# Softmax of k over the nodes, once over ten tiles or in blocks of eight and two tiles

## The chip, the cores and the metric

The kernel runs on one core of one Trainium2 chip. The metric is the device time of one execution in microseconds (us); the median of several executions is compared. TensorE does matrix products, VectorE (DVE in the rows) and ScalarE (ACT) do elementwise work, GpSimd (POOL) fills constants, SyncE (SP) starts nearly all transfers.

## The reference

`x` has 1250 nodes of 512 features, and the graph has 21,250 weighted edges. Cut to what matters:

```python
xn = _layernorm(x)
x = x + gnn(xn, edges) + mix(xn)            # gnn: segment_sum((xn @ weight)[src] * edge_weight, dst) + bias

def mix(x):                                 # 8 heads of 64, 32 slices for each head
    x_mid = (x @ W_in + b_in) split into heads
    q, k, v = x_mid @ Wq, x_mid @ Wk, x_mid @ Wv
    q = softmax(q, axis=slices)
    k = softmax(k, axis=nodes)              # over all 1250 nodes
    kv = einsum('bhns,bhnc->bhsc', k, v)
    return einsum('bhns,bhsc->bhnc', q, kv) joined @ W_out + b_out

x = x + ffn(_layernorm(x))                  # gates from a softmax pooling over nodes, the 2 best of 8 experts
```

## The kernel before

The nodes are held as T = 10 tiles of 128. The instructions of each engine are written out by hand in program order, and the engines meet only at semaphores. Each of the eight PSUM banks has a written list of users (`uses`, L218): `wait_free` waits until the user before in the same bank is drained, `wait_filled` until TensorE has filled a bank, `wait_drained` until it has been read out.

**The adjacency matrix.** The edges are turned into a dense 1250 x 1250 matrix in 25 lots of ten five-row blocks, called groups here, numbered 0 to 24. For each group VectorE builds one-hot tiles (`edge_tiles`, L1137, L1141, L1145), TensorE multiplies them (`adj_signal`, 30 small matmuls, L565), ScalarE copies the result to one of two `stage` buffers (`groups`, L805), and SyncE writes the buffer to device memory (L380). Since there are two buffers, the copy of group g waits for the transfer of group g - 2. From group 17 on SyncE also loads finished rows back as `AT` (L388), one piece of 128 rows behind each group's transfer; the first of these loads, behind group 17, is preceded by `wait_filled(sp, ("qk", T - 1))` (L385), because `AT` lies over the weights that the last projection reads. The last two pieces follow all 25 groups (L394). The table `SLOTS` (L67) says at which place of the program which group stands: three in each step t = 3 to 9, then one each in four places behind the loop.

**The loop over tiles, t = 0 to 11.** For tile t TensorE projects `xn` to `support` (L582) and to `qk` (L610, L582), and turns the normalised q of tile t - 2 (`turn_q`, L573). VectorE does the softmax of q (`softmax_q`, `share_q`), takes the rest of `support` (`rest_support`), and keeps a running maximum of k over the tiles (`run_k`, L1182). ScalarE copies k of tile t - 1 to `k_sb` (L879), takes the exponent of q (L880) and copies the turned q (L884). In step 9 the order on VectorE is group 18, `softmax_q(8)`, `rest_support(8)`, group 19, `share_q(7)`, `run_k(7)`, group 20. On ScalarE the copy of k of tile 7 stands behind the copy of group 17, and the copy of k of tile 8 behind that of group 20.

**Behind the loop.** TensorE turns the running maximum of all ten tiles (L620), makes four products `w_vo` (L625) in banks 4 to 7, does group 21, spreads the maximum to all partitions (L629), does group 22, and then multiplies k with `xn` (L638): ten matmuls for each half h of the 256 k columns, with groups 23 and 24 among those of h = 0. VectorE subtracts the maximum from `k_sb` in three parts (L1223), ScalarE takes the exponents (L896), VectorE sums them over the tiles (L1230), TensorE over the nodes (L648), and ScalarE scales each half by the reciprocal sum while it copies it from the bank (L903). `turn_kxn` (L658) turns the two halves, VectorE copies them (L1277), and `mid_t` (L696) follows; from there on come the products with the adjacency matrix (L684 to L686), the second layer norm, the gates and the experts.

Of the kernel before, what the change touches and what calls it, by code (L numbers as in the profile page):

```python
# [13 lines left out]
P = 128  # L14
# [4 lines left out]
def build(nc, x, src, dst, edge_weight, gnn_w, gnn_b, w_in, w_in_turned, b_in, two_q_k, two_v_turned, w_out, b_out,  # L19
# [48 lines left out]
    K_PARTS = [(0, 3), (3, 6), (6, T)]  # L68
# [8 lines left out]
    with ctx:  # L77
# [69 lines left out]
        k_max_t = sb("k_max_t", [P, 2])  # L147
        k_share = sb("k_share", [P, 2])
# [57 lines left out]
        k_part, at = carve(x_t_space, at, P, [D // 2])  # L206
# [3 lines left out]
        def S(name):  # L210
# [12 lines left out]
            XT[:6] + ["covered"] + XT[6:] + ["k_max_t"]  # L223
            + [("x2_t", m) for m in range(0, T, 2)]  + [("expert", i) for i in range(2, 2 * T, 4)],
            ["b_qk_row", "b_qk"] + QT + ["k_max_b"]
            + [("x2_t", m) for m in range(1, T, 2)]  + [("expert", i) for i in range(3, 2 * T, 4)],
            [("w_qk", 0)] + SUP[0::2] + [("w_vo", 0), ("kxn", 0)] + [("out", m) for m in range(0, T, 4)]
            + ["pooled"] + [("hid", i) for i in range(0, 12, 4)],
            [("w_qk", 1)] + SUP[1::2] + [("w_vo", 1), ("kxn", 1), ("z", 0)] + [("out", m) for m in range(1, T, 4)]
            + ["gates"] + [("hid", i) for i in range(1, 12, 4)],  # L230
            [("w_qk", 2)] + QK[0::2] + [("w_vo", 2), "k_sum", ("kxn_t", 0), ("z", 1)]
            + [("out", m) for m in range(2, T, 4)] + ["score_max"] + [("hid", i) for i in range(2, 12, 4)],
            [("w_qk", 3)] + QK[1::2] + [("w_vo", 3), ("kxn_t", 1), "mid_t"] + [("out", m) for m in range(3, T, 4)]
# [254 lines left out]
        def _(pe):  # L488
# [97 lines left out]
            for t in range(T + 2):  # L586
                if t < T:
# [15 lines left out]
                    adj_signal(slot_groups(3 * t + 1))  # L603
                    wait_free(pe, ("qk", t))
# [6 lines left out]
                    project(("qk", t), t, w_qk_hi, w_qk_lo, False)  # L611
                    adj_signal(slot_groups(3 * t + 2))
# [3 lines left out]

            wait_free(pe, "k_max_t")
            pe.wait_ge(S("k_run"), T - 1)
            for h in range(2):
                last = nc.tensor.transpose(pt("k_max_t")[:, P * h:P * h + P], k_run[:, P * h:P * h + P], ident[:])  # L620
            end(last, "k_max_t")
            pe.wait_ge(S("w_out_in"), 16)
            for p in range(C):
                wait_free(pe, ("w_vo", p))
                end(mm(pt(("w_vo", p))[:], two_vt[:], w_out_sb[:, p, :], start=True, stop=True), ("w_vo", p))  # L625
            adj_signal(slot_groups(3 * T))
            wait_free(pe, "k_max_b")
            pe.wait_ge(S("k_diag"), 2)
            end(mm(pt("k_max_b")[:, 0:2 * P], ones[:], k_diag[:].rearrange("p h n -> p (h n)"),  # L629
                   start=True, stop=True), "k_max_b")  # L630
            adj_signal(slot_groups(3 * T + 1))
            for h in range(2):
                wait_free(pe, ("kxn", h))
                for t in range(T):
                    for i, (a, b) in enumerate(K_PARTS):
                        if h == 0 and t == a:
                            pe.wait_ge(S("k_exp"), i + 1)
                    last = mm(pt(("kxn", h))[:], k_sb[:, t, P * h:P * h + P], xn[:, t, :],  # L638
                              start=(t == 0), stop=(t == T - 1))
                    if t == T - 1:  # L640
                        end(last, ("kxn", h))
                    if t % (T // 2) == T // 2 - 1:
                        adj_signal(slot_groups(3 * T + 2 + 2 * h + t // (T // 2)))
                if h == 0:
                    wait_free(pe, "k_sum")
                    pe.wait_ge(S("k_part"), 1)
                    for i in range(2):
                        last = mm(pt("k_sum")[:, i:i + 1], k_part[:, P * i:P * i + P], ones[:, 0:1],  # L648
                                  start=True, stop=True)
                    end(last, "k_sum")  # L650

            def turn_kxn(h):
                wait_drained(pe, ("kxn", h))
# [146 lines left out]
        def _(act):  # L800
# [64 lines left out]
            for t in range(T + 2):  # L865
# [11 lines left out]
                if 1 <= t <= T:  # L877
                    act.wait_ge(S("q_less"), t)
                    cp(k_sb[:, t - 1, :], pt(("qk", t - 1))[:, D // 2:D]).then_inc(drained[turn[("qk", t - 1)][0]], 1)  # L879
                    nc.scalar.activation(q_buf[:, (t - 1) % 4, :], q_buf[:, (t - 1) % 4, :], ACT.Exp  # L880
                                         ).then_inc(S("q_exp"), 1)
                if t >= 2:
                    wait_filled(act, ("q_t", t - 2))
                    cp(q_t[:, :, P * (t - 2):P * (t - 1)],  # L884
                       pt(("q_t", t - 2))[:, 0:2 * P].rearrange("p (h n) -> p h n", h=2)
                       ).then_inc(drained[turn[("q_t", t - 2)][0]], 1)
            for p in range(C):
# [3 lines left out]
            for i, (a, b) in enumerate(K_PARTS):  # L891
                if b < T:
                    act.wait_ge(S("k_less"), i + 1)
                else:
                    wait_drained(act, "k_max_b")
                nc.scalar.activation(k_sb[:, a:b, :], k_sb[:, a:b, :], ACT.Exp).then_inc(S("k_exp"), 1)  # L896
            for h in range(2):
                for k in range(2):
                    groups(3 * T + 2 + 2 * h + k)
                if h == 0:  # L900
                    wait_drained(act, "k_sum")
# [603 lines left out]
```

## Time and profile before

| what | value |
|---|---|
| median of 3 runs | 347.65 us (346.13 to 349.01) |
| the profiled execution | 349.86 us |
| its span, first to last instruction | 348.1 us |
| TensorE busy | 297.4 us (85%) |
| VectorE busy | 230.0 us (66%) |
| ScalarE busy | 136.1 us (39%) |
| mean granted TensorE clock | 0.941 |

The span is the profiled execution without 1.8 us that lie around it. A granted clock of 1.00 is 2.4 GHz, one of 0.50 is 1.2 GHz. Busy times of engines overlap, so they don't add up to the span.

### The profile page before, as it was taken

Reading aid. Unit: us, or ns where it says so; the run is one execution under the profiler, and the core shown is the slowest. Engines: PE = TensorE matmul, PEld = TensorE weight load, DVE = VectorE, ACT = ScalarE, POOL = GpSimd, SP = SyncE. Lnnn points to the kernel's source line nnn. Section 1 sums busy time; section 2 is a strip of 40 time slices with the busy share of each in tenths; the row PEclk is TensorE's granted clock in tenths of the full one; section 3 lists DMA queues with packets and bytes.
Section 4 is the critical chain, followed back from the end, with each engine's and each line's share of the span. In section 5 each row is a group of like instructions: output and inputs, shape, how many; then the busy total and the mean of one; then the engine's idle time right before and its main releaser. Section 6 shows DMA issues by size and latency. Waiting matters only on the chain.

```text
span 348.1 us, 5428 instructions
## 1 busy us (share of the span) xinstructions
PE 297.4 (85%) x2091; PEld 225.3 (65%) x2091; DVE 230.0 (66%) x479; ACT 136.1 (39%) x245; POOL 13.9 (4%) x32
## 2 busy tenths in 40 slices
PE   0999979699989538998989999999972299999994
PEld 0967668578867314456658888888851278876763
DVE  5899999699989356904255667777757315425665
ACT  0545223224433035214142226666645138653432
POOL 4170000000000001000000000000000000000000
PEclk9999989989999858999999999999996569999999
DMA  7980014435553594998500000000000350001122
GB/s 249 376 248 7 0 31 80 67 59 64 84 84 63 122 204 85 207 169 251 217 2 0 0 3 0 0 0 3 0 0 0 126 177 0 2 0 60 61 92 84
DMA packets 44173, 28.54 MB, mean 82 GB/s; under 512 B 34622, under 2 KB 36307, under 8 KB 44147
## 3 DMA queue, kind: packets, MB, share of 16 engines
q1 hardware_dynamic: 42323, 26.62, 31.1%
q10 hardware_dynamic: 1344, 1.18, 1.1%
q0 software_dynamic: 480, 0.39, 0.5%
q8 instruction: 17, 0.28, 0.4%
q14 instruction: 9, 0.07, 0.1%
HBM read 19.37 MB, written 8.81 MB: 81 GB/s over the span
## 4 chain that ended last, share of the span: by engine, by line
PE 66%; DVE 15%; DMA 9%; ACT 5%; issue 3%; SPq 1%; DVEq 0%; ACTq 0%
PE bank L771 9%; PE bank L794 8%; DMA adjacency<-stage 7%; PE bank L582 7%; PE bank L684 7%; PE bank L686 7%; PE bank L685 7%; PE bank L638 5%; PE bank L565 4%; PE bank L625 2%; DVE stats L1029 2%; PE bank L733 1%; PE bank L717 1%; PE bank L734 1%; PE bank L732 1%
## 5 line engine op out<-in xcount | busy, mean ns | idle before, releaser
L684 PE MATMUL bank<-sup_hi,a_hi 128*128 128x512 f32 x100 | 40.2, 402 | 0.5 <-DVE a_lo L1288 0.5
L686 PE MATMUL bank<-sup_hi,a_lo 128*128 128x512 f32 x100 | 39.6, 396 | 0.0
L685 PE MATMUL bank<-sup_lo,a_hi 128*128 128x512 f32 x100 | 39.5, 395 | 0.0
L805 ACT COPY stage<-bank 125x500 f32<-125x500 f32 x25 | 14.5, 579 | 54.7 <-DMA adjacency<-stage 28.3
L565 PEld LDWEIGHTS bank<-hot_space 128*128 128x128 bf16 x750 | 21.6, 97 | 12.9 <-issue 12.8
L565 PE MATMUL bank<-hot_space 128*128 128x50 bf16 x750 | 23.6, 185 | 6.5 <-DVE hot_space L1145 6.5
L1145 DVE TENSOR_TENSOR hot_space<-hot_space,wgt_b 128x1500 bf16<-128x1500 bf16 x25 | 23.3, 932 | 0.0
L684 PEld LDWEIGHTS bank<-sup_hi,a_hi 128*128 128x128 f32 x100 | 18.8, 188 | 5.0 <-issue 0.9
L686 PEld LDWEIGHTS bank<-sup_hi,a_lo 128*128 128x128 f32 x100 | 18.8, 188 | 4.5
L685 PEld LDWEIGHTS bank<-sup_lo,a_hi 128*128 128x128 f32 x100 | 18.8, 188 | 4.1
L1141 DVE TENSOR_TENSOR hot_space<-key_h,iota_h 128x1280 bf16<-128x1280 f16 x25 | 20.4, 817 | 0.0
L935 ACT ACTIVATE spread<-moments,eps 128x1 f32<-128x1 f32 x10 | 2.9, 294 | 41.7 <-DVE moments L1353 41.7
L638 PE MATMUL bank<-xn,x_space 128*128 128x512 f32 x40 | 17.9, 598 | 1.6 <-ACT x_space L896 1.6
L771 PE MATMUL bank<-x_hi,w_hi 128*128 128x512 f32 (+1 forms) x48 | 12.3, 380 | 6.0 <-ACT w_hi L955 6.0
L1428 DVE TENSOR_TENSOR hid_lo<-hid,hid_hi 128x512 fp32r<-128x512 f32 (+1 forms) x12 | 7.2, 603 | 13.9 <-ACT hid_hi L973 13.9
L1455 DVE TENSOR_TENSOR pre<-bank,e_b 128x512 f32<-128x512 f32 x10 | 6.9, 692 | 11.4 <-PE bank L794 11.4
L1288 DVE TENSOR_TENSOR a_lo<-adj_space,a_hi 128x1280 fp32r<-128x1280 f32 x9 | 13.3, 1483 | 1.6 <-ACT a_hi L915 1.5
L573 PE MATMUL bank<-ident,q_buf 128*128 128x128 f32 x20 | 4.7, 319 | 10.7 <-DVE q_buf L1173 10.7
L638 PEld LDWEIGHTS bank<-xn,x_space 128*128 128x128 f32 x40 | 7.4, 190 | 9.8 <-issue 9.8
L794 PE MATMUL bank<-w_hi,hid_hi 128*128 128x512 f32 x40 | 13.6, 422 | 0.0
L771 PEld LDWEIGHTS bank<-x_hi,w_hi 128*128 128x128 f32 x48 | 8.6, 200 | 7.4 <-issue 6.1
L582 PE MATMUL bank<-w_gnn_hi,x_t_hi 128*128 128x512 f32 x40 | 13.0, 449 | 0.0
(254 smaller groups left out, 639.2 us busy)
## 6 DMA issues: line engine op xcount, KB each, us to landing
adj_space<-adjacency SPq DMA_DIRECT2D x9, 625.0 KB, 7.5
adjacency<-stage SPq DMA_DIRECT2D x25, 218.8 KB
x_sb<-in_x SPq DMA_DIRECT2D x10, 256.0 KB, 7.9
out_y<-x_a SPq DMA_DIRECT2D x7, 256.0 KB
w_in_t<-in_w_in_turned ACTq DMA_DIRECT2D x1, 1024.0 KB, 8.2
adj_space<-in_L_gnn_weight SPq DMA_DIRECT2D x4, 256.0 KB, 7.8
adj_space<-in_L_mix_W_out SPq DMA_DIRECT2D x1, 1024.0 KB, 7.6
w_in_sb<-in_L_mix_W_in SPq DMA_DIRECT2D x1, 1024.0 KB, 10.8
```

The costliest lines, as they stand in the source:

```text
L565: last = mm(pt(("adj", g))[:, SPAN * i:SPAN * (i + 1)], hot_row[:, g % RING, i], hot_col[:, g % RING, k, i], start=(k == 0), stop=(k == 2))
L582: last = mm(pt(use)[:], x_part[:, c, :], w_part[:, c, :], start=(first and i == c == 0), stop=(i == 2 and c == C - 1))
L638: last = mm(pt(("kxn", h))[:], k_sb[:, t, P * h:P * h + P], xn[:, t, :], start=(t == 0), stop=(t == T - 1))
L684: mm(pt(("out", m))[:], hi, sup_hi[:, k, :], start=(k == 0), stop=False)
L685: mm(pt(("out", m))[:], hi, sup_lo[:, k, :], start=False, stop=False)
L686: mm(pt(("out", m))[:], lo, sup_hi[:, k, :], start=False, stop=False)
L771: last = mm(pt(("hid", i))[:, 0:n1 - n0], w[:, e, half, c, :], x2[:, c, n0:n1], start=(w is w1_hi and x2 is x2_hi and c == 0), stop=(w is ...
L794: last = mm(pt(use)[:], a[:, HC * e + c, P * m:P * m + P], w[:, e, c, :], start=(e == 0 and a is hid_hi and w is w2_hi and c == 0), stop=( ...
L805: cp(out_ap, in_ap).then_inc(drained[turn[use][0]], 1)
L1141: tt(hot_row[:, slot].rearrange("p q (n two) -> p q n two", two=2), key_h[:, tiles].unsqueeze(2).to_broadcast([P, Q, P // 2, 2]), key_pair ...
L1145: tt(hot_col[:, slot].rearrange("p k q (n two) -> p k q n two", two=2), hot_place[:, g % 2].rearrange("p q (n two) -> p q n two", two=2).u ...
L1288: tt(a_lo[m % 2][:], AT[:, :, P * m:P * m + P], a_hi[m % 2][:].bitcast(F32), ALU.subtract).then_inc(S("a_lo"), 1)
```

## The change

The ten tiles of k are split into block 0 (tiles 0 to 7) and block 1 (tiles 8 and 9), and each block gets its own maximum, exponents and sums. The maximum of block 0 is turned and spread within step 9 of the loop, before k of tiles 8 and 9 has been copied, and the products of block 0 with `xn` start from its exponents alone. The blocks' sums and products are joined at the end: `k_fade` is the exponent of each block's maximum less the common one, `k_share` is that divided by the whole sum; ScalarE copies the product of block 0 scaled by its share, and VectorE adds the product of block 1 times its own (`scalar_tensor_tensor`). The loop ends with t = 9; what steps 10 and 11 did stands behind it in another order. In step 9 `run_k(7)` moves ahead of group 18 on VectorE. The four `w_vo` products use banks 4 and 5 twice, in place of banks 4 to 7. The diff, cut to the parts that the text speaks of, first TensorE's, then ScalarE's, then VectorE's:

```diff
-    K_PARTS = [(0, 3), (3, 6), (6, T)]
+    K_BLOCKS = [(0, T - 2), (T - 2, T)]
+    K_PARTS = [(0, (T - 2) // 2), ((T - 2) // 2, T - 2), (T - 2, T)]
...
-            for t in range(T + 2):
+            for t in range(T):
...
                     project(("support", t), t, w_gnn_hi, w_gnn_lo, True)
                     adj_signal(slot_groups(3 * t + 1))
+                    if t == T - 1:
+                        turn_top(0)
                     wait_free(pe, ("qk", t))
...
                     project(("qk", t), t, w_qk_hi, w_qk_lo, False)
+                    if t == T - 1:
+                        spread_top(0)
                     adj_signal(slot_groups(3 * t + 2))
                 if t >= 2:
                     turn_q(t - 2)
...
             for p in range(C):
                 wait_free(pe, ("w_vo", p))
                 end(mm(pt(("w_vo", p))[:], two_vt[:], w_out_sb[:, p, :], start=True, stop=True), ("w_vo", p))
...
+            product(0, 0, 0)
             adj_signal(slot_groups(3 * T))
+            product(0, 0, 1)
+            turn_q(T - 2)
+            turn_top(1)
             adj_signal(slot_groups(3 * T + 1))
+            product(0, 1, 0)
+            spread_top(1)
+            adj_signal(slot_groups(3 * T + 2))
+            product(0, 1, 1)
+            adj_signal(slot_groups(3 * T + 3))
+            turn_q(T - 1)
+            wait_free(pe, "k_sum")
+            pe.wait_ge(S("k_part"), 2)
+            for i in range(2):
+                for h in range(2):
+                    last = mm(pt("k_sum")[:, 2 * i + h:2 * i + h + 1], k_part[:, i, P * h:P * h + P], ones[:, 0:1],
+                              start=True, stop=True)
+            end(last, "k_sum")
             for h in range(2):
+                product(1, h)
...
+            for t in range(T):
...
+                if t >= 1:
+                    take_qk(t - 1)
+                if t >= 2:
+                    take_q(t - 2)
+            for p in range(2):
+                drain(("w_vo", p), w_vo[:, p, :], pt(("w_vo", p))[:])
+            exp_k(0)
+            for p in range(2, C):
+                drain(("w_vo", p), w_vo[:, p, :], pt(("w_vo", p))[:])
+            exp_k(1)
+            take_qk(T - 1)
             groups(3 * T)
+            take_q(T - 2)
             groups(3 * T + 1)
+            exp_k(2)
...
+            for t in range(T):
...
+                if t == T - 1:
+                    run_k(t - 2)
                 if t < T:
                     edge_tiles(slot_groups(3 * t))
...
+                if t == T - 1:
+                    top_of(0)
+                    rest_support(t)
...
+            less_top(0)
+            softmax_q(T - 1)
+            share_q(T - 2)
+            edge_tiles(slot_groups(3 * T))
             run_k(T - 1)
+            edge_tiles(slot_groups(3 * T + 1))
+            top_of(1)
+            share_q(T - 1)
...
+            edge_tiles(slot_groups(3 * T + 2))
+            less_top(1)
+            edge_tiles(slot_groups(3 * T + 3))
+            for i, (a, b) in enumerate(K_BLOCKS):
+                v.wait_ge(S("k_exp"), 2 + i)
+                tr(k_part[:, i, :], k_sb[:, a:b, :].rearrange("p t n -> p n t"), AX.X, ALU.add
+                   ).then_inc(S("k_part"), 1)
...
+            for h in range(2):
+                wait_filled(v, ("kxn", 1, h))
+                wait_drained(v, ("kxn", 0, h))
+                nc.vector.scalar_tensor_tensor(out=kxn[:, h, :], in0=pt(("kxn", 1, h))[:], scalar=k_share[:, 1, h:h + 1],
+                                               in1=kxn[:, h, :], op0=ALU.mult, op1=ALU.add
+                                               ).then_inc(drained[turn[("kxn", 1, h)][0]], 1)
```

Where the order moves, first on VectorE at the start of step 9, before the change. The row L1145 is the end of group 17, the three rows behind it are group 18, and `drained7` is the bank that held qk of tile 7:

```order
L1145 TENSOR_TENSOR hot_space<-hot_space,wgt_b 128x1500 [waits hot_place]
L1137 TENSOR_TENSOR hot_space<-place_h,iota_h 128x500 [waits filled0]
L1141 TENSOR_TENSOR hot_space<-key_h,iota_h 128x1280
L1145 TENSOR_TENSOR hot_space<-hot_space,wgt_b 128x1500 [waits hot_place]
L1158 TENSOR_REDUCE q_red<-bank 128x8 [waits filled3,filled6]
L1159 TENSOR_TENSOR q_buf<-bank,q_red 128x256 [waits v_link]
```

And the same place with the change, where the lines have other numbers (L1190 is the end of group 17):

```order
L1190 TENSOR_TENSOR hot_space<-hot_space,wgt_b 128x1500 [waits hot_place]
L1231 TENSOR_TENSOR k_run<-k_run,x_space 128x256 [waits k_run,drained7]
L1182 TENSOR_TENSOR hot_space<-place_h,iota_h 128x500 [waits filled0]
L1186 TENSOR_TENSOR hot_space<-key_h,iota_h 128x1280
L1190 TENSOR_TENSOR hot_space<-hot_space,wgt_b 128x1500 [waits hot_place]
L1203 TENSOR_REDUCE q_red<-bank 128x8 [waits filled3,filled6]
```

The maximum with k of tile 7, which stood behind group 19, now stands ahead of group 18, with its wait for ScalarE's copy of k.

Then on TensorE behind group 20, before the change: three tiles of q, the running maximum, and the four `w_vo` products in four banks:

```order
L573 MATMUL bank<-ident,q_buf 128x128 [waits q_ready,drained3]
L573 MATMUL bank<-ident,q_buf 128x128
L573 MATMUL bank<-ident,q_buf 128x128 [waits q_ready,drained3]
L573 MATMUL bank<-ident,q_buf 128x128
L620 MATMUL bank<-ident,k_run 128x128 [waits k_run,drained2]
L620 MATMUL bank<-ident,k_run 128x128
L625 MATMUL bank<-adj_space,two_vt 128x512 [waits drained4,w_out_in]
L625 MATMUL bank<-adj_space,two_vt 128x512 [waits drained5]
L625 MATMUL bank<-adj_space,two_vt 128x512 [waits drained6]
L625 MATMUL bank<-adj_space,two_vt 128x512 [waits drained7]
```

And with the change, from q of tile 7 (L581) to the first products of k with `xn` (L658):

```order
L581 MATMUL bank<-ident,q_buf 128x128 [waits q_ready,drained3]
L581 MATMUL bank<-ident,q_buf 128x128
L649 MATMUL bank<-adj_space,two_vt 128x512 [waits drained4,w_out_in]
L649 MATMUL bank<-adj_space,two_vt 128x512 [waits drained5]
L649 MATMUL bank<-adj_space,two_vt 128x512 [waits drained4]
L649 MATMUL bank<-adj_space,two_vt 128x512 [waits drained5]
L658 MATMUL bank<-xn,x_space 128x512 [waits drained4,k_exp]
L658 MATMUL bank<-xn,x_space 128x512 [waits k_exp] x3
```

Two of the `w_vo` products now stand ahead of everything that needs q of tile 8, and the third waits until ScalarE has drained the first.

Last, TensorE at the end of the products before the change, from group 24 on:

```order
L565 MATMUL bank<-hot_space 128x50 [waits hot_ready,drained0]
L565 MATMUL bank<-hot_space 128x50 x29
L648 MATMUL bank<-ones,x_t_space 128x1 [waits k_part,drained6]
L648 MATMUL bank<-ones,x_t_space 128x1
L638 MATMUL bank<-xn,x_space 128x512 [waits drained5]
L638 MATMUL bank<-xn,x_space 128x512 x9
```

And with the change:

```order
L573 MATMUL bank<-hot_space 128x50 x29
L581 MATMUL bank<-ident,q_buf 128x128 [waits q_ready,drained3]
L581 MATMUL bank<-ident,q_buf 128x128
L679 MATMUL bank<-ones,x_t_space 128x1 [waits k_part,drained3]
L679 MATMUL bank<-ones,x_t_space 128x1 x3
L658 MATMUL bank<-xn,x_space 128x512 [waits drained6,k_exp]
L658 MATMUL bank<-xn,x_space 128x512 [waits k_exp]
L658 MATMUL bank<-xn,x_space 128x512 [waits drained7,k_exp]
L658 MATMUL bank<-xn,x_space 128x512 [waits k_exp]
L691 MATMUL bank<-ident,x_space 128x128 [waits drained6]
```

Behind the sums there were ten products, and now there are four.

## Rows read from the trace of the kernel before

**Rows 1.** The chain that ended last, 113 to 165 us: start, length, what.

```profile
113.59 2.96 PE bank L582 x12
...
116.56 0.34 SPq L388
...
117.43 7.14 DMA adjacency<-stage
...
124.59 0.58 ACT stage L805
...
149.66 8.71 PE bank L638 x20
...
161.04 3.81 PE bank L696 x32
```

**Rows 2.** TensorE in order of time: start, length, what, idle before and its releaser.

```profile
108.65 0.91 PE L565 MATMUL bank<-hot_space 128*128 128x50 bf16 x30 [0.72 <-DVE hot_space L1145]
...
127.05 0.66 PE L573 MATMUL bank<-ident,q_buf 128*128 128x128 f32 x2 [9.48 <-DVE q_buf L1173]
...
135.83 0.68 PE L629 MATMUL bank<-x_t_space,ones 128*128 128x256 f32 x2
...
138.81 4.53 PE L638 MATMUL bank<-xn,x_space 128*128 128x512 f32 x10 [1.56 <-ACT x_space L896]
...
149.07 0.58 PE L648 MATMUL bank<-ones,x_t_space 128*128 128x1 f32 x4
```

**Rows 3.** VectorE in order of time, 106 to 148 us and one row near the end.

```profile
106.51 0.41 DVE L1137 TENSOR_TENSOR hot_space<-place_h,iota_h 128x500 bf16<-128x500 f16 x1
...
108.43 0.41 DVE L1158 TENSOR_REDUCE q_red<-bank 128x8 f32<-128x256 f32 x1
...
112.75 0.42 DVE L1182 TENSOR_TENSOR k_run<-k_run,x_space 128x256 f32<-128x256 f32 x1
...
136.54 2.95 DVE L1223 TENSOR_TENSOR x_space<-x_space,bank 128x768 f32<-128x768 f32 x3 [2.88 <-PE bank L629]
...
143.24 4.55 DVE L1230 TENSOR_REDUCE x_t_space<-x_space 128x256 f32<-128x2560 f32 x1
...
342.45 0.75 DVE L1441 SCALAR_TENSOR_TENSOR x_b<-post,gate_b,x_b 128x512 f32<-128x512 f32 x1
```

**Rows 4.** ScalarE in order of time, 108 to 164 us.

```profile
108.24 0.38 ACT L879 COPY x_space<-bank 128x256 f32<-128x256 f32 x1
...
125.89 0.40 ACT L879 COPY x_space<-bank 128x256 f32<-128x256 f32 x1
...
131.54 0.59 ACT L805 COPY w_vo<-bank 128x512 f32<-128x512 f32 x1 [2.06 <-PE bank L625]
...
158.39 0.69 ACT L903 ACTIVATE x_space<-bank,k_share 128x512 f32<-128x512 f32 x1 [7.80 <-PE bank L638]
...
163.68 0.30 ACT L911 CAST a_hi<-adj_space 128x128 fp32r<-128x128 f32 x1 [1.72 <-DMA adj_space<-adjacency]
```

**Rows 5.** The chain again: a group, transposes and a projection, in step 4.

```profile
56.17 0.75 PE bank L565 x30
...
57.39 2.79 PE bank L582 x12
```

**Rows 6.** The same work in step 5, TensorE in order of time, then from the chain.

```profile
68.16 0.97 PE L565 MATMUL bank<-hot_space 128*128 128x50 bf16 x30 [2.66 <-DVE hot_space L1145]
...
70.06 3.83 PE bank L582 x12
```

**Rows 7.** Windows of 1 us: busy of PE, PEld, DVE, ACT, POOL; PEclk; DMA.

```profile
69.00:70.00 1.00, 1.00 (x9) 1.00 (x6) 1.00 (x3) 0.58 (x1) 0.00 (x0) 0.50 0.04 2
120.00:121.00 1.00, 0.00 (x0) 0.00 (x0) 0.00 (x0) 0.00 (x0) 0.00 (x0) 0.52 1.45 269
133.00:134.00 1.00, 1.00 (x3) 0.53 (x2) 0.66 (x1) 0.59 (x1) 0.00 (x0) 0.65 0.19 75
138.00:139.00 1.00, 0.19 (x1) 0.22 (x2) 1.00 (x2) 1.00 (x2) 0.00 (x0) 1.00 0.88 165
```

More of the change, by code:

```diff
@@ L584, in project, with turn_top, spread_top @@
                 end(last, use)
-            for t in range(T + 2):
+            def turn_top(i):
+                wait_free(pe, f"k_top{i}")
+                if i == 0:
+                    pe.wait_ge(S("k_run"), K_BLOCKS[0][1] - 1)
+                else:
+                    pe.wait_ge(S("k_last"), 1)
+                best = k_run if i == 0 else k_last
+                for h in range(2):
+                    last = nc.tensor.transpose(pt(f"k_top{i}")[:, P * h:P * h + P], best[:, P * h:P * h + P], ident[:])
+                end(last, f"k_top{i}")
+            def spread_top(i):
+                wait_free(pe, f"k_all{i}")
+                pe.wait_ge(S("k_diag"), 2 * i + 2)
+                end(mm(pt(f"k_all{i}")[:, 0:2 * P], ones[:], k_diag[:].rearrange("p h n -> p (h n)"),
+                       start=True, stop=True), f"k_all{i}")
+            for t in range(T):
                 if t < T:
@@ L614, in _ @@
                     turn_q(t - 2)
[L617 to L621, printed above, removed]
             pe.wait_ge(S("w_out_in"), 16)
@@ L625, in _, with product @@
                 end(mm(pt(("w_vo", p))[:], two_vt[:], w_out_sb[:, p, :], start=True, stop=True), ("w_vo", p))
+            def product(block, h, half=None):
+                a, b = K_BLOCKS[block] if half is None else K_PARTS[half]
+                for t in range(a, b):
+                    pe.wait_ge(S("k_exp"), [i for i, (_, end_) in enumerate(K_PARTS) if t < end_][0] + 1)
+                    if t == K_BLOCKS[block][0]:
+                        wait_free(pe, ("kxn", block, h))
+                    last = mm(pt(("kxn", block, h))[:], k_sb[:, t, P * h:P * h + P], xn[:, t, :],
+                              start=(t == K_BLOCKS[block][0]), stop=(t == K_BLOCKS[block][1] - 1))
+                if b == K_BLOCKS[block][1]:
+                    end(last, ("kxn", block, h))
@@ L626, in _ @@
+            product(0, 0, 0)
             adj_signal(slot_groups(3 * T))
[L627 to L630, printed above, removed]
+            product(0, 0, 1)
+            turn_q(T - 2)
+            turn_top(1)
             adj_signal(slot_groups(3 * T + 1))
-            for h in range(2):
[L633 to L650, printed above, removed]
@@ L889, in _ @@
             groups(3 * T)
+            take_q(T - 2)
             groups(3 * T + 1)
[L891 to L896, printed above, removed]
-            for h in range(2):
[L898 to L901, printed above, removed]
-                wait_filled(act, ("kxn", h))
-                nc.scalar.activation(kxn[:, h, :], pt(("kxn", h))[:], ACT.Copy, scale=k_share[:, h:h + 1]
-                                     ).then_inc(drained[turn[("kxn", h)][0]], 1)
+            exp_k(2)
@@ new lines, in _ @@
+            groups(3 * T + 2)
+            act.wait_ge(S("k_gap"), 1)
+            nc.scalar.activation(k_fade[:], k_fade[:], ACT.Exp).then_inc(S("k_fade"), 1)
+            groups(3 * T + 3)
+            take_q(T - 1)
+            act.wait_ge(S("k_share"), 1)
+            for h in range(2):
+                wait_filled(act, ("kxn", 0, h))
+                nc.scalar.activation(kxn[:, h, :], pt(("kxn", 0, h))[:], ACT.Copy, scale=k_share[:, 0, h:h + 1]
+                                     ).then_inc(drained[turn[("kxn", 0, h)][0]], 1)
```

105 lines of the change are left out of this document (61 added, 44 removed).

## The prediction

> **What bounds the kernel now.** I read the chain that ended last first, then TensorE, VectorE and ScalarE in order of time around its longest wait, then windows of 1 us for the granted clock. Over most of the span the chain lies on TensorE, but not at 117 us. There it leaves TensorE for a SyncE issue at 116.56 and a transfer of 7.14 us, which ends in ScalarE's copy of group 20 at 124.59 [rows 1]. TensorE stands idle for 9.48 us, until 127.05 [rows 2]. The reason is in the code: the load behind group 17 waits for the last projection `qk(9)`, the transfer of group 18 is queued behind that load, and group 20 waits for the buffer. ScalarE works in order, so k and q of tile 8 come later still. I call the start of that copy Z; it is 124.59 now. From Z to `mid_t` at 161.04 it takes 36.45 us [rows 1], nearly all of it TensorE's work and short waits. What follows `mid_t` is not touched and takes on whatever `mid_t` gains or loses. So there are two questions: when is Z, and how long is it from Z to `mid_t`?
>
> **Ahead of Z.** Z hangs on the end of `qk(9)`: a later end moves the issue, the transfer and the copy by as much. Three things that the change does stand ahead of it.
>
> 1. On VectorE `run_k(7)` now precedes group 18. It needs k of tile 7, which ScalarE copies at 108.24 for 0.38 us, so until 108.62 [rows 4]; that copy follows the copy of group 17, and the change does not move it. The operation takes 0.42, so the tiles of group 18 start at 109.04 instead of 106.51: 2.53 us late [rows 3]. All that is queued on VectorE is late by the same. TensorE starts group 18 at once when its tiles are there (it waited 0.72 for them already [rows 2]), so its idle time becomes 0.72 + 2.53 = 3.25 us. Nothing covers it: the projection of tile 9 stands behind group 18.
> 2. `turn_top(0)` puts two transposes ahead of `qk(9)`. Two took 0.66 at 1.2 GHz [rows 2], so I take half, 0.33.
> 3. The clock. After an idle time of 2.66 us the granted clock fell to half (0.50 in the window at 69), and a group, four transposes and a projection took from 68.16 to 73.89 = 5.73 us; the same at full clock took from 56.17 to 60.18 = 4.01 [rows 5 to 7]. The difference is 1.72. After an idle time of 1.56 the clock stayed at 1.00 at 138 [rows 2, 7]. 3.25 is nearer to the first row, so I take 1.7; the bounds are 0 and 1.7.
>
> The Trainium skill (TensorE: Matmul & The Clock Gate, "What's actually happening") calls half speed the default, which activity lifts. By that rule a wait put on TensorE costs its own length and a slow stretch behind it, which speaks against the change, and the trace agrees: a wait of 2.66 us was followed by a projection of 3.83 in place of 2.79 [rows 5, 6]. Without the slow stretch the sum below would be 1.7 lower.
>
> Sum: 2.53 + 0.33 + 1.7 = 4.56 us. Spreading the maximum (`spread_top(0)`), subtracting it, and the two first `w_vo` products lie behind `qk(9)` and ahead of Z, in the old wait, and cost nothing. So the wait itself does not go: TensorE finishes those two products some 4 us after `qk(9)` and stands again, since the third needs its bank drained by ScalarE, which is held by the copy of group 20.
>
> **From Z to `mid_t`.** Now 36.45 us. With the change, step by step:
>
> - ScalarE after Z: the copy of group 20, k, exponent and q. The row that now stands next starts at 125.89, so 1.30 after Z [rows 4]; there the first `w_vo` copy stands, 0.59 [rows 4]. TensorE goes on at Z + 1.9. The exponents of block 0 (four tiles at a time) come while it works on the last two `w_vo` products.
> - TensorE's work up to the place of the sums: two `w_vo` products and 16 with block 0, at 0.88 each (ten took 8.71 [rows 1]; a `w_vo` product has the same shape) = 15.8; four groups at 0.75 [rows 5] = 3.0; six transposes for q and the second maximum = 1.0; `spread_top(1)` at most 0.68 [rows 2], I take 0.5. Together 20.3.
> - The clock: it fell at 120 and came back at about 133.7 [rows 7]. The first `w_vo` product ended at 131.5, when its copy starts [rows 4]; with the transposes ahead of it TensorE worked from about 129 on, so 4.6 us at half, 2.3 lost. The new wait is about 6 us, so I put in the same 2.3. The sums' place is reached at Z + 24.5.
> - The sums wait for VectorE. Its last steps follow `spread_top(1)`, which ends 5.3 us ahead of that place (two groups, four products, two transposes), at Z + 19.2. Then subtraction of two tiles, 2.95 / 5 = 0.59; tiles of group 24, 108.43 - 106.51 = 1.92; the sum over tiles, 4.55 in all, now in two parts [rows 3]. That is 7.06, so Z + 26.3: TensorE waits 1.8 us. This is the new wait. Behind it are queued the four products of block 1. Since 1.8 is nearer to 1.56 than to 2.66, I leave the clock at full.
> - Four sums in place of two: twice 0.45 (0.58 less the overlap of the next matmul [rows 2]) = 0.9. Four products: 3.5. Products end at Z + 30.7.
> - Joining. Before, from the end of the products at 158.37 [rows 1] to `mid_t` it took 2.67, of which ScalarE's scaling is 0.69 [rows 4]. In its place stands VectorE's multiply and add, which the trace shows only with both inputs in SBUF, 0.75 [rows 3]. From below the bound is the scaling row of 0.69 and from above twice 0.75; I take 0.75, the same operation on the same size. Two transposes of the first half now wait for it as well: 0.33. So 2.67 - 0.69 + 0.75 + 0.33 = 3.06. The scaling of block 0 and four VectorE operations on a few numbers (each at most the 0.42 of a 128x256 operation) lie beside the 3.5 us of products; without that cover they would cost up to 2.4.
>
> `mid_t` starts at Z + 33.8, which is 2.65 us less than 36.45. It gains from the two `w_vo` products in the old wait and from the wait of 1.56 for exponents that goes, and gives part back at the sums. The adjacency transfers keep their distance from Z: group 24 ends near Z + 24, and its copy stood at about Z + 24.7 before. The last rows came at 163.68, Z + 39.1 [rows 4]; TensorE wants them after `mid_t` (3.81 [rows 1]) and nine of ten steps of about 0.7, Z + 43.9, so some 4 us are left.
>
> **Sum.** 4.56 - 2.65 = +1.9 us. The profiled execution of 349.86 would become 351.8. It stands 2.2 above the median of 347.65, within the spread of the runs, so I put the difference on the median: 349.55, say 349.6 us, 0.5% more. About 1%, 3.5 us, is what a measurement of this kernel can tell from no change.
>
> **Rivals.**
>
> A. The clock does not fall at group 18. For it: an idle time of 2.66 dropped it once, one of 1.56 did not, and 3.25 here is a little wait between busy stretches like both. Against it: it is longer than the one that did. Then 4.56 - 1.7 - 2.65 = +0.2: 347.9 us.
>
> B. Z does not move, because group 18 is not what `qk(9)` waits for, or the copy of tile 7 comes ahead of the tiles of group 18 in other executions. For it: SyncE issues, not TensorE, end the wait. Against: in the chain the twelve matmuls of `qk(9)` end at 116.55 and the issue stands at 116.56 [rows 1]. Then 0.33 - 2.65 = -2.3: 345.3 us. With a shorter slow stretch behind Z as well, up to 2.3 more: 343.
>
> C. Slower: the new wait at the sums, 1.8 us, halves the clock. It decides from the point where an idle time counts as the 2.66 did and not as the 1.56. Then the four products, the sums and the transposes run in a slow stretch like the one at 69, which cost 1.7: +3.6, 351.2 us. A slower sum over tiles (two short reductions in place of one long) would push the wait to that side.
>
> **How the numbers follow.** Forecast 0.45, A 0.27, B 0.10, C 0.13, and 0.05 for what I don't see (0.03 slower, 0.02 faster). The range from 346.0 to 352.0 leaves out most of B below, and above it C where terms that I have as bounds come out at their upper ends (the 1.5 of the join, the 2.4 without cover). Slower by over 1% (above 351.1): 0.03, about half of C and 0.13 of the forecast's 0.45, together 0.22. Faster by over 1% (below 344.2): 0.02 and about half of B, 0.07. The same: 0.71.
>
> **What would show it.** In the trace with the change VectorE should stand idle about 2 us ahead of `run_k(7)`, and group 18 should start on TensorE near 111.2 with an idle time of some 3.2 us; PEclk in the windows from 111 to 115 decides between the forecast and A. `qk(9)` should end between 119.4 and 121.1, Z be 127.5 to 129.2, and a wait of 5 to 7 us stand between the second and the third `w_vo` product. TensorE should wait 1 to 2.5 us for the sums, and `mid_t` start about 34 us after Z. I am wrong if group 18 starts before 109, if `mid_t` follows Z in over 36 or under 31.5 us, or if anything behind `mid_t` waits for the last rows of the adjacency.

## The result, and the profile after

| | before | with the change |
|---|---|---|
| median | 347.71 us (346.13 to 349.01) | 355.44 us (353.02 to 357.64) |
| the profiled execution | 349.86 us | 355.51 us |
| its span | 348.1 us | 353.8 us |
| mean granted TensorE clock | 0.941 | 0.927 |

The ratio is 1.021, 95% interval 1.0149 to 1.0271: slower, by more than the range of the prediction allowed (346.0 to 352.0 us). The span is cut below at the points that the prediction uses: `turn_q(6)`, the two transposes of q ahead of group 18 on TensorE; the end of `qk(9)`; Z, ScalarE's copy of group 20; and `mid_t`.

| stretch | before | predicted | after |
|---|---|---|---|
| start to `turn_q(6)` | 107.5 | 107.5 | 108.2 |
| to SyncE's issue behind `qk(9)` | 9.04 | 13.60 | 14.52 |
| to Z | 8.03 | 8.03 | 7.64 |
| Z to `mid_t` | 36.45 | 33.80 | 37.31 |
| `mid_t` to the end | 187.1 | 187.1 | 186.1 |

Two stretches missed, by 0.9 and 3.5 us; the 37.31 is also over the 36 that the prediction named as a sign of being wrong. Disturbed executions are left out of all ratios here, but the profiles of e3 and e9 below are of such, so of those two single stretches are used and not the span. The other three (0.7 longer, 0.4 and 1.0 shorter) I take as what executions differ by: the start up to `turn_q(6)`, which no run below edits, took from 106.2 to 113.1 us in them.

The chain that ended last, with the change (start, length, what). It answers to [rows 1]:

```profile
113.25 5.05 PE bank L590 x12
...
119.75 2.98 PE bank L590 x12
...
122.75 0.34 SPq L396
...
123.61 6.76 DMA adjacency<-stage
...
130.39 0.58 ACT stage L838
...
136.14 4.60 PE bank L658 x8
...
152.94 4.27 DVE x_t_space L1299 x2
...
157.35 1.02 PE bank L679 x8
158.38 5.25 PE bank L658 x8
...
164.46 0.44 PE bank L691 x2
164.90 0.92 issue
165.82 0.42 PE bank L691 x2
```

The reader is to see three things. The chain has the same shape as before up to Z, only later: projection, SyncE issue, transfer, copy. It leaves TensorE a second time ahead of the last products, for VectorE's sums over tiles (L1299), where before those products followed on TensorE without a stop (149.66, ten of them). And four products of block 1 (L658 x8, two matmuls each) take 5.25 us; four of block 0 take 3.52 at full clock, and 4.60 right behind the long wait (136.14).

TensorE in order of time (start, length, engine, line, what, in brackets the idle time before and who ended it), with the change; it answers to [rows 2]:

```profile
108.23 0.42 PE L581 MATMUL bank<-ident,q_buf 128*128 128x128 f32 x2
111.85 1.41 PE L573 MATMUL bank<-hot_space 128*128 128x50 bf16 x30 [3.20 <-DVE hot_space L1190]
...
132.36 3.78 PE L649 MATMUL bank<-adj_space,two_vt 128*128 128x512 f32 x4 [6.47 <-ACT w_vo L838]
...
157.35 1.02 PE L679 MATMUL bank<-ones,x_t_space 128*128 128x1 f32 x8 [1.91 <-DVE x_t_space L1299]
...
164.46 0.44 PE L691 MATMUL bank<-ident,x_space 128*128 128x128 f32 x2 [0.63 <-DVE x_space L1314]
165.82 0.63 PE L691 MATMUL bank<-ident,x_space 128*128 128x128 f32 x4 [0.92 <-issue]
167.70 3.81 PE L729 MATMUL bank<-x_space,w_in_sb 128*128 128x128 f32 x32 [1.25 <-DVE x_space L1359]
```

The wait of 9.48 is now one of 6.47, and three small ones have come: 3.20 ahead of group 18, 1.91 ahead of the sums, and 0.92 between the two turns, which ends in "issue", not on an engine.

VectorE in order of time, against [rows 3]:

```profile
109.36 0.42 DVE L1231 TENSOR_TENSOR k_run<-k_run,x_space 128x256 f32<-128x256 f32 x1 [3.04 <-ACT x_space L900]
...
152.94 4.26 DVE L1299 TENSOR_REDUCE x_t_space<-x_space 128x256 f32<-128x2048 f32 x2
...
163.65 0.75 DVE L1314 SCALAR_TENSOR_TENSOR x_space<-bank,k_share,x_space 128x512 f32<-128x512 f32 x1 [1.36 <-PE bank L658]
```

`run_k(7)` waits for ScalarE's copy of k of tile 7, as foretold. The sum in two parts takes 4.26 (4.55 in one). The multiply and add out of a bank takes the 0.75 that the row with both inputs in SBUF had.

Windows of 1 us with the change (columns as in [rows 7]; the number behind the POOL column is PEclk):

```profile
112.00:113.00 1.00, 1.00 (x29) 1.00 (x27) 0.96 (x3) 0.00 (x0) 0.00 (x0) 0.50 0.00 0
117.00:118.00 1.00, 1.00 (x4) 0.66 (x2) 0.00 (x0) 0.00 (x0) 0.00 (x0) 0.56 0.00 0
118.00:119.00 1.00, 1.00 (x33) 0.86 (x32) 0.00 (x0) 0.58 (x1) 0.00 (x0) 1.00 0.00 0
...
137.00:138.00 1.00, 1.00 (x2) 0.46 (x2) 0.00 (x0) 1.00 (x3) 0.83 (x1) 0.50 0.47 145
139.00:140.00 1.00, 1.00 (x4) 0.43 (x3) 1.00 (x3) 0.00 (x0) 0.00 (x0) 1.00 0.00 0
...
157.00:158.00 1.00, 0.65 (x6) 0.68 (x7) 0.21 (x1) 0.00 (x0) 0.00 (x0) 1.00 0.77 239
159.00:160.00 1.00, 1.00 (x2) 0.34 (x2) 0.16 (x1) 0.80 (x2) 0.00 (x0) 0.50 1.08 180
161.00:162.00 1.00, 1.00 (x2) 0.34 (x1) 0.46 (x1) 0.00 (x0) 0.00 (x0) 0.50 0.76 246
163.00:164.00 1.00, 0.83 (x4) 0.28 (x2) 0.35 (x1) 0.00 (x0) 0.00 (x0) 1.00 0.67 155
```

TensorE's clock is at half through group 18 and the projection of `support` behind it, again through the end of the `w_vo` products and the first of block 0, and again during the products of block 1. The Trainium skill (TensorE: Matmul & The Clock Gate, "What's actually happening") has half speed as the state that TensorE falls back to unless activity holds it off. The wait of 1.91 and the 0.50 that begins in the window at 159 agree, so the 1.91 did not go the way of the wait of 1.56 at 138.81 before [rows 2, 7], after which the clock stayed.

Last, the branch on missing edges, which stands between the two turns in TensorE's program (operation, count, durations in ns, first and last start). Before, at L668:

```profile
L668 PEldq TENSOR_LOAD <-missing_i x1: 489/489/489, 152.3 to 152.3; - x1
```

With the change, its load (L701) and its compare (L702):

```profile
L701 PEldq TENSOR_LOAD <-missing_i x1: 493/493/493, 164.6 to 164.6; - x1
...
L702 PEldq COMPARE_BRANCH  x1: 220/220/220, 165.4 to 165.4; - x1
```

Before, TensorE's sequencer loaded the number at 152.3, while the products ran until 158.37, so it cost nothing. With the change it loads at 164.6, right behind the transposes of the first half that waited until 164.46, and the 0.92 of "issue" follows. The Trainium skill (Perfetto Trace Analysis, "Tensor Engine Instruction (MATMUL, LD_WEIGHTS)") has the sequencer ready for the next instruction as soon as it has pushed one into the wait queue, ahead of the point at which that one's semaphores are satisfied. The row at 164.6 does not agree, since the load followed two transposes whose wait ended at 164.46. The row at 152.3 does not test it: there the last wait ahead of the load was for ScalarE's copy of the first half, done at 150.59.

### The profile page after: what moved, and what is told of

It reads as the page before. It is cut to its first block, busy times and chain, and to the rows that moved or that the text cites. A ratio compares the mean times of both kernels' runs of the same rounds, so it can differ in the third digit from the quotient of the medians.

```text
span 353.8 us, 5462 instructions
## 1 busy us (share of the span) xinstructions
PE 303.5 (86%) x2099; PEld 229.5 (65%) x2099; DVE 233.1 (66%) x489; ACT 135.5 (38%) x246; POOL 13.9 (4%) x32
## 4 chain that ended last, share of the span: by engine, by line
PE 71%; DVE 14%; DMA 7%; ACT 4%; issue 3%; SPq 1%; DVEq 0%; ACTq 0%
PE bank L590 13%; PE bank L804 8%; PE bank L827 8%; PE bank L717 7%; PE bank L718 7%; PE bank L719 7%; PE bank L658 5%; DMA adjacency<-stage 5%; PE bank L573 4%; DVE hot_space L1190 1%; DVE x_t_space L1299 1%; PE bank L515 1%; PE bank L767 1%; PE bank L765 1%; PE bank L766 1%
## 5 line engine op out<-in xcount | busy, mean ns | idle before, releaser
L1190 DVE TENSOR_TENSOR hot_space<-hot_space,wgt_b 128x1500 bf16<-128x1500 bf16 x25 | 23.3, 934 | 0.0
L658 PE MATMUL bank<-xn,x_space 128*128 128x512 f32 x40 | 21.2, 680 | 0.0
L919 ACT CAST sup_hi<-bank 128x512 fp32r<-128x512 f32 x10 | 5.9, 585 | 24.9 <-PE bank L590 24.9
L658 PEld LDWEIGHTS bank<-xn,x_space 128*128 128x128 f32 x40 | 8.4, 218 | 10.1 <-issue 10.1
L590 PE MATMUL bank<-w_gnn_hi,x_t_hi 128*128 128x512 f32 x40 | 14.5, 493 | 0.0
```

Of the source, the lines that this page charges most:

```text
L590: last = mm(pt(use)[:], x_part[:, c, :], w_part[:, c, :], start=(first and i == c == 0), stop=(i == 2 and c == C - 1))
L658: last = mm(pt(("kxn", block, h))[:], k_sb[:, t, P * h:P * h + P], xn[:, t, :], start=(t == K_BLOCKS[block][0]), stop=(t == K_BLOCKS[block ...
L1190: tt(hot_col[:, slot].rearrange("p k q (n two) -> p k q n two", two=2), hot_place[:, g % 2].rearrange("p q (n two) -> p q n two", two=2).u ...
```

## The experiments

The theory after the result: (a) `run_k(7)` ahead of group 18 costs its wait and a slow stretch behind it; (b) the wait at the sums costs itself and a slow stretch; (c) the branch behind the first turn costs 0.9; (d) without these the blocks give what was predicted from Z on. The main rival to each is that other work takes up the time, so that undoing it gives nothing. Ratios are to the kernel before, timed beside each on the same chip.

**e1: `run_k(7)` behind group 18 again.** The changed kernel, and on VectorE `run_k(7)` behind group 18 and `rest_support(8)`. That is still ahead of group 19, behind which it stood in the kernel before:

```diff
-                if t == T - 1:
-                    run_k(t - 2)
                 if t < T:
                     edge_tiles(slot_groups(3 * t))
...
                     rest_support(t - 1)
+                if t == T - 1:
+                    run_k(t - 2)
```

> Only the place of run_k(7) on VectorE differs from the changed kernel: it stands behind group 18 and the rest of support of tile 8, no longer ahead of group 18. Theory (the wait ahead of group 18 and the slow clock behind it): TensorE's idle time ahead of group 18 falls from 3.20 us to under 1, the clock stays at 1.00 there, the copy of group 20 comes 4.5 to 5.5 us earlier, and the time falls from 355.4 to about 350.5 us. Rival (what is lost is lost behind that copy, and the wait was covered by the transfer): the copy of group 20 stays within 1 us of where it was and the time within 1.5 us of 355.4.

Ratio 1.0067 (1.0022 to 1.0112). From `turn_q(6)` to the issue it takes 8.41 us in place of 14.52, and group 18 no longer waits. TensorE in order of time, from the sums on:

```profile
148.82 1.34 PE L679 MATMUL bank<-ones,x_t_space 128*128 128x1 f32 x8 [1.91 <-DVE x_t_space L1299]
150.03 6.74 PE L658 MATMUL bank<-xn,x_space 128*128 128x512 f32 x8
...
160.99 6.40 PE L729 MATMUL bank<-x_space,w_in_sb 128*128 128x128 f32 x32 [1.25 <-DVE x_space L1359]
```

Here the wait of the same 1.91 cost more: the block-1 products took 6.74 in this view (5.38 in the changed kernel) and `mid_t` 6.40 in place of 3.81. So (a) holds in its place, and part of what it gave was lost again to the clock in this execution.

**e2: the same move alone, in the kernel before.**

```diff
+                if t == T - 1:
+                    run_k(t - 2)
                 if t < T:
                     edge_tiles(slot_groups(3 * t))
...
-                if 3 <= t <= T:
+                if 3 <= t <= T and t != T - 1:
                     run_k(t - 2)
```

> The kernel before, with one move alone: run_k(7) ahead of group 18 on VectorE. Theory: an idle time of about 3 us on TensorE ahead of group 18, half the clock behind it, the copy of group 20 some 4.5 to 5.5 us later, and 352.5 us in place of 347.7. Rival A (the wait costs its own length and no slow stretch): about 350.2 us. Rival B (the transfer covers it): within 1 us of 347.7.

Ratio 1.0152 (1.0097 to 1.0207), or 5.3 us of 350.07. TensorE in order of time, group 18:

```profile
110.17 1.41 PE L565 MATMUL bank<-hot_space 128*128 128x50 bf16 x30 [3.44 <-DVE hot_space L1145]
```

Idle time and slow group as in the changed kernel, and 14.21 us from `turn_q(6)` to the issue. This one moved operation makes up most of what the change lost; nothing else of the change is in this kernel. The rival without a slow stretch, 350.2 us for 347.7 or 1.007, lies outside the interval.

**e3: the sum over the tiles of block 0 earlier.** The changed kernel, where `part_of(i)` is the body of the old loop:

```diff
             edge_tiles(slot_groups(3 * T + 1))
+            part_of(0)
             top_of(1)
...
             edge_tiles(slot_groups(3 * T + 3))
-            for i, (a, b) in enumerate(K_BLOCKS):
-                v.wait_ge(S("k_exp"), 2 + i)
-                tr(k_part[:, i, :], k_sb[:, a:b, :].rearrange("p t n -> p n t"), AX.X, ALU.add
-                   ).then_inc(S("k_part"), 1)
+            part_of(1)
```

> The changed kernel, with the sum over tiles of block 0 on VectorE ahead of top_of(1), where VectorE stood idle for 4.74 us, and only the sum of block 1 in its old place. Theory (the wait at the sums costs its 1.9 us and the slow stretch behind it 1.75): TensorE waits under 0.5 us for the sums, the products of block 1 take 3.5 us in place of 5.25, and the time falls by 3.6 to about 351.8 us. Rival (the slow stretch has another cause than this wait): the products still take over 5 us, and the time falls by 1.9 at most, to 353.5 or more.

Ratio 1.0095 (1.0048 to 1.0142). The chain from the sums on:

```profile
159.79 1.05 PE bank L679 x8
160.85 3.56 PE bank L658 x8
...
168.49 5.44 PE bank L729 x32
```

The wait is 0.74, where under 0.5 was expected: it now ends with ScalarE's copy of q, no longer with VectorE's sum. The products run at full clock, and Z to `mid_t` takes 34.11 in place of 37.31. Of these 3.2 us 2.9 are at the sums (1.17 of wait and 1.69 of products) and 0.4 in a shorter slow stretch behind Z, so (b) holds; e7 shows the same wait and products. `mid_t` itself ran slow in this execution.

**e4: the branch ahead of both turns.** The changed kernel, with `turn_kxn(0)` moved behind the branch:

```diff
-            turn_kxn(0)
-
             pe.wait_ge(S("missing_known"), 1)
...
+            turn_kxn(0)
             turn_kxn(1)
```

> The changed kernel, with the branch on the count of missing edges on TensorE ahead of the first turn_kxn, in place of between the two. Theory (the transposes' wait holds the branch back, and its 1.2 us come behind the join): the idle time of 0.92 us ahead of the last transposes goes, mid_t starts 0.8 to 1.1 us closer to the end of the products, and the time falls by about 0.9 to 354.5 us. Rival (the idle time is the wait for the bank): no change in that distance, 355.4 us.

Ratio 1.0138 (1.0073 to 1.0203). The chain:

```profile
160.76 5.25 PE bank L658 x8
...
166.84 0.67 PE bank L691 x4
...
169.16 3.81 PE bank L728 x32
```

From the end of the products (166.01) to `mid_t` it takes 3.15 us, against 4.07 (163.63 to 167.70) in the changed kernel and 3.06 predicted. The 0.92 is the branch's, so (c) holds in the trace. In the time it is too small to be told from the changed kernel, since the intervals overlap.

**e5 and e6: TensorE kept busy in the waits.** Both are the changed kernel with matmuls into banks that are free and written over later; they leave nothing out. e5 puts twelve ahead of group 18, e6 two, of another shape, ahead of the sums:

```diff
+                    if t == T - 1:
+                        wait_drained(pe, ("x_t", t))
+                        wait_free(pe, ("support", t))
+                        for c in range(12):
+                            mm(pt(("support", t))[:], x_t_hi[:, t % 2, c % C, :], w_gnn_hi[:, c % C, :], start=True, stop=True)
                     adj_signal(slot_groups(3 * t))
...
+            wait_free(pe, ("kxn", 1, 0))
+            for c in range(2):
+                mm(pt(("kxn", 1, 0))[:], k_sb[:, 0, 0:P], xn[:, 0, :], start=True, stop=True)
             wait_free(pe, "k_sum")
```

> The changed kernel, with twelve more matmuls of the form of the projection (2.8 us at full clock) on TensorE ahead of group 18, in the wait of 3.20 us; their result is written over at once, so nothing is left out. The wait of VectorE stays as it is. Theory (wait and slow clock are two costs): group 18 starts no earlier, the clock stays at 1.00 behind it, from group 18's start to the end of qk(9) it takes 8.2 us in place of 10.9, and the time falls by 2.7, a ratio to the kernel before of about 1.013 in place of 1.021. Rival (the slow stretch is not made by this idle time): the 10.9 us stay, and the ratio too.

> The changed kernel, with two more products (1.75 us at full clock) on TensorE ahead of the sums, in the wait of 1.91 us; their result is written over at once. Theory (this wait makes the slow stretch behind it): the four products of block 1 take 3.5 us in place of 5.25, the time falls by 1.75, a ratio of about 1.016. Rival (the slow stretch comes from elsewhere): they still take over 5 us, and the ratio stays at 1.021.

e5: ratio 1.0153 (1.0088 to 1.0219). TensorE in order of time:

```profile
111.06 2.99 PE L625 MATMUL bank<-w_gnn_hi,x_t_hi 128*128 128x512 f32 x12
114.61 0.92 PE L573 MATMUL bank<-hot_space 128*128 128x50 bf16 x30 [0.56 <-DVE hot_space L1195]
```

The group starts no earlier against `turn_q(6)` (3.72 behind it, 3.62 in the changed kernel), but it runs at full clock, and `support` behind it takes 2.82 in the chain (5.05 above), and `turn_q(6)` to the issue falls from 14.52 to 11.89. So of the 5.48 us by which this stretch grew, 2.6 are the clock, 0.26 the two transposes of `turn_top(0)`, and the rest the wait. At the sums this execution had a longer slow stretch (products 6.61 in the chain), so the ratio shows none of it.

e6: ratio 1.0088 (1.0010 to 1.0166). TensorE in order of time:

```profile
157.01 1.02 PE L682 MATMUL bank<-ones,x_t_space 128*128 128x1 f32 x8 [0.23 <-DVE x_t_space L1302]
157.90 3.68 PE L658 MATMUL bank<-xn,x_space 128*128 128x512 f32 x8
...
165.66 5.19 PE L732 MATMUL bank<-x_space,w_in_sb 128*128 128x128 f32 x32 [1.25 <-DVE x_space L1362]
```

With TensorE busy, the sums come 2.36 after the last `turn_q` (2.33 in the changed kernel), and the products are back at 3.68. So it is the idle time that slows the products and not what they read. But `mid_t`, behind the three short waits of the join, took 5.19. Whether the added matmuls brought that slow stretch on is not shown: e1 and e3 have a slow `mid_t` without them.

**e7: e1, e3 and e4 together.**

> The changed kernel with three moves together: run_k(7) behind group 18, the sum over tiles of block 0 ahead of top_of(1), the branch ahead of the first turn_kxn. Theory (the three costs add up: 5.5 ahead of the copy of group 20, 3.2 at the sums, 0.9 at the join): mid_t starts 33 to 33.5 us behind that copy, and the time is 3 to 4 us under that of the kernel before, a ratio of 0.988 to 0.992. Rival (another wait takes their place): a ratio over 0.996.

Ratio 0.9928 (0.9869 to 0.9986). TensorE in order of time:

```profile
128.98 3.78 PE L649 MATMUL bank<-adj_space,two_vt 128*128 128x512 f32 x4 [6.48 <-ACT w_vo L837]
...
153.55 3.68 PE L658 MATMUL bank<-xn,x_space 128*128 128x512 f32 x8
...
160.39 3.81 PE L728 MATMUL bank<-x_space,w_in_sb 128*128 128x128 f32 x32 [1.44 <-DVE x_space L1362]
```

`turn_q(6)` to the issue takes 8.44, Z to `mid_t` 33.37. So (d) holds: the three costs taken away, the blocks are worth 0.7%, and the changed kernel's loss lies in these three places. The ratio came out just above the 0.988 to 0.992 that was expected and below the rival's 0.996, which its interval does not exclude; that no other wait took their place is read from the trace. The wait of 6.48 is still there.

**e8, e9 and e11: the first load of finished rows behind group 18's transfer.** That load waits for `qk(9)` and held the transfer behind it up. Only SyncE is edited, in e7's kernel (e8), in the kernel before (e9) and in the changed one (e11):

```diff
-                k = early_row(g)
-                if k is not None:
+                ks = [] if early_row(g) in (None, 0) else [0, 1] if early_row(g) == 1 else [early_row(g)]
+                for k in ks:
```

> As the kernel with the three moves, and on SyncE the first load of finished rows, which waits for qk(9), stands behind the transfer of group 18, together with the second load, in place of behind that of group 17. Theory (the long wait on TensorE is the transfer of group 18 queued behind that load): group 18's transfer starts 3 to 5 us ahead of the end of qk(9), the copy of group 20 follows its own matmuls within 3 us, TensorE's wait ahead of the third w_vo product falls from about 7 us to under 3, and the ratio to the kernel before falls by 0.015 to 0.025 more. Rival (the transfers then are the bound at the end, or group 19's transfer is as late): the gain ahead of mid_t is given back, in waits of TensorE on the last rows behind mid_t or ahead of group 21, and the ratio stays within 0.005 of the one with the three moves.

> The kernel before, with one move alone: on SyncE the first load of finished rows stands behind the transfer of group 18, together with the second. Theory (the wait of 9.5 us on TensorE is this queue's, and the blocks only filled a part of it): the wait falls to under 2 us, the copy of group 20 comes about 7 us earlier, the slow stretch behind it goes, and the ratio to the kernel before is 0.970 to 0.980, within 0.008 of the one of the kernel with blocks, the three moves and the later load (0.969). Rival (without blocks the exponents then hold TensorE for longer): a ratio of 0.985 or more.

> The changed kernel with the later load alone, without the three moves. Theory (the three costs stand for themselves): the copy of group 20 follows its own matmuls, the idle times ahead of group 18 and at the sums stay, and the ratio lies between 0.985 and 0.997, some 0.02 above that of the kernel that has the three moves too. Rival (the three costs only counted because the transfer stood in the way): a ratio of 0.975 or less.

| kernel | ratio | interval | TensorE's wait behind group 20 | Z to `mid_t` |
|---|---|---|---|---|
| e8 (e7's) | 0.9691 | 0.9640 to 0.9742 | none | 30.95 |
| e9 (before) | 0.9784 | 0.9727 to 0.9841 | 3.00 and 0.95 | 37.70 |
| e11 (changed) | 0.9845 | 0.9795 to 0.9895 | none | 34.87 |

ScalarE in order of time in e8, where Z now follows the group's own matmuls:

```profile
120.32 0.58 ACT L837 COPY stage<-bank 125x500 f32<-125x500 f32 x1 [2.47 <-PE bank L573]
```

And TensorE in e8, where the four `w_vo` products stand together:

```profile
120.32 3.95 PE L649 MATMUL bank<-adj_space,two_vt 128*128 128x512 f32 x8
```

The old wait was worth 2.2% by itself (e9), with the softmax as it was. TensorE's wait in e9 was 3.0, where under 2 was expected:

```profile
123.10 0.41 PE L573 MATMUL bank<-ident,q_buf 128*128 128x128 f32 x2 [3.00 <-DVE q_buf L1173]
```

Between e9 and e8 lies 0.9%, on two chips and with intervals that overlap, so what the blocks with their three repairs add to e9 is not settled. e8 is 3.1% faster than the kernel before, the fastest here. e11 gained 3.2% of the kernel on e10, and came out just below its expected 0.985 to 0.997; its interval excludes the rival's 0.975, so the three costs stand without the long wait too.

**e10: the changed kernel again,** timed beside e9 and e11.

> The changed kernel once more, unaltered, beside the others of this call: a ratio to the kernel before of about 1.02, idle times of TensorE of 3.2 us ahead of group 18 and 1.9 at the sums, and slow stretches behind both.

Ratio 1.0168 (1.0114 to 1.0222). Waits of 3.21 ahead of group 18 and 1.91 ahead of the sums: the same places, the same lengths.

## Why the prediction was wrong

The places were the foreseen ones, but at the sums the clock fell where the prediction left it at full, and two slow stretches and the join were too small in its sum. All of these went to one side.

- **"2.53 us late" for `run_k(7)`: right.** TensorE idled 3.20 against 3.25, and VectorE 3.04 where about 2 was foretold. e2 and e1 show that this line costs it, alone or within the change. Two transposes for `turn_top(0)`: 0.26, taken at 0.33.
- **"So I take 1.7; the bounds are 0 and 1.7": mis-sized.** Group 18 and `support` took 6.45 (111.85 to 118.30), 2.7 more than the 3.74 of before, which end with this row of the chain:

```profile
109.56 2.82 PE bank L582 x12
```

The row from step 5 was one slow stretch, and I made its cost an upper bound. One sample of how long a slow stretch lasts bounds nothing: behind the same wait of 3.2 the extra was 2.7 in e4 and e10 as well, but 1.6 in e3 and 1.2 in e11. e5, with TensorE busy, gave 2.6 back. This is 1.0 us of the miss. Rival A, no fall at all, is out.
- **Z moves with the end of `qk(9)`: right.** The transfer was 0.4 shorter, as transfers vary. Rival B is out.
- **"The same 2.3" for the slow stretch behind Z: 0.8 too little.** TensorE went on 1.97 after Z, near the 1.9 predicted, but the clock stayed at half to past 138: the two `w_vo` products and the first products of block 0 took 3.78 and 4.60, where full clock would have been about 1.76 and 3.52, so 3.1 was lost. In other executions the same two steps lost from 2.2 (e1, e5) to 3.2 (e4), so 2.3 was at the low end.
- **"TensorE waits 1.8 us" at the sums: right at 1.91. "Since 1.8 is nearer to 1.56 than to 2.66, I leave the clock at full": the step that failed.** The clock fell to half behind this wait, and the products took 5.25 in place of 3.5, and rival C, which had 0.13, happened. e3, e6 and e7 take the wait away and have 3.56, 3.56 and 3.56 in the chain; e1, e4, e5, e10 and e11 keep it and have 5.25 to 6.61. Two waits of before with different outcomes gave no threshold, and nearness to one of them was no reason to give rival C only 0.13.
- **The join of 3.06: 4.07.** Multiply and add came at 0.75, as taken. The branch between the turns was left out of the sum because it cost nothing before, where the sequencer did it beside the products. Once the first turn waits for VectorE it stands on the path: 0.92, which e4 takes away.

By these steps: 1.9 predicted, and 1.0 + 0.8 + 0.1 (sums 1.02 for 0.9) + 1.75 + 1.0 of misses, less 0.4 for the transfer and 0.4 for steps of little weight and the stretches that nothing changed, make 5.7 to 5.8. The span grew by 5.7. The ratios, 1.021 and in e10 1.0168, stand for 7 and 6 us, and the medians above lie 7.7 apart. The profiled execution before stood 2.2 above its median and the one with the change at its own, so about 2 of these 7.7 us are in neither trace's steps. e7's 33.37 from Z to `mid_t` is near the 33.8, but partly by chance: its wait at the sums is 0.73 where 1.8 was put in, and behind Z it lost 2.9 to the clock where 2.3 was.

Still open: which idle times end in a slow clock, and for how long. The trace gives the same wait of 1.25 ahead of `mid_t` with `mid_t` at 3.81 (changed), 5.19 (e6) and 6.40 (e1). So a wait's own length doesn't settle it, and no run here tells what else does.

## What to carry to other kernels

When an instruction is moved ahead in a queue, look up when its input is ready: one early `run_k` of 0.42 us made VectorE wait 3 us and everything on TensorE with it, and the half clock added 1.2 to 2.7 us to the 2.5 of the delay. A new wait of TensorE like the 1.91 us here should be priced with a slow stretch behind it, of a length that one sample does not bound. Better is to move work of another engine ahead until the wait is gone (e3). Filling it with matmuls that nobody needs kept the products fast (e6), but left the wait itself. And before a softmax is rebuilt to fit into a wait, see what holds the wait open: here one load in SyncE's queue, and moving it was worth more than the blocks (e9).

## What the hardware showed that was not expected

- An idle time of 1.91 us was followed by half clock in all six executions profiled with it (the changed kernel's, e1, e4, e5, e10, e11), while 1.56 in the kernel before and in e2 was not.
- Keeping TensorE busy through a wait brought the products back to 3.68, yet `mid_t` then ran slow (5.19 for 3.81). In e8, where the wait at the sums was 0.74 and nothing filled it, `mid_t` took 5.44 as well.
- TensorE's sequencer did a load and a branch beside running products (152.3 against an end at 158.37), but not ahead of transposes that waited for a drained bank (164.6, behind 164.46). The load took 0.49, the compare 0.22 to 0.35, and left between the turns they held TensorE up for 0.92 to 1.07 us (the changed kernel, e1, e3, e5, e6, e10, e11).
- One strided sum over ten tiles took 4.55 us, and two over eight and two tiles 4.26 together: the split cost no extra.
